# Everything behind the scans rearranged: last run written out, weights prepared earlier, mirrored frequencies summed ahead of the inverse transform, output in six steps, transfers over two queues

**Profiler page.** The page is one execution under the profiler, slowest core; times in us unless marked ns, Lnnn a source line. Parts: engine busy times, 40 slices in busy tenths (PEclk is TensorE's granted clock), DMA queues, the critical chain, the costliest instruction groups (busy, mean ns, idle before and its releaser), DMA issues. The chain is left out here.

```text
span 1164.6 us, 14595 instructions; the slowest of 8 cores (1155.7 to 1164.6 us)
## 1 busy us (share of the span) xinstructions
PE 922.5 (79%) x4558; PEld 343.3 (29%) x4558; DVE 901.6 (77%) x1225; ACT 715.7 (61%) x1405; POOL 676.0 (58%) x383
## 2 busy tenths in 40 slices
PE   1996888988988988988988965745379399969993
PEld 0331132221222222222222210100067255545541
DVE  4006999999999999999999999996357377726785
ACT  1465876786786786786786784542155345526774
POOL 2024787897897897897897887865520034300122
PEclk9998988998999999999999976876689899989997
DMA  9048768599489489589688588790365892193011
GB/s 237 6 99 234 202 189 220 136 243 224 132 241 227 139 231 235 148 223 220 172 222 212 147 234 201 183 250 4 86 200 167 182 206 115 81 182 63 1 55 55
DMA packets 82493, 192.33 MB, mean 165 GB/s; under 512 B 10560, under 2 KB 42432, under 8 KB 81104
## 3 DMA queue, kind: packets, MB, share of 16 engines
q1 hardware_dynamic: 79472, 176.95, 61.0%
q10 hardware_dynamic: 2944, 14.44, 3.4%
HBM read 155.71 MB, written 35.65 MB: 164 GB/s over the span
## 5 line engine op out<-in xcount | busy, mean ns | idle before, releaser
L874 POOL TENSOR_TENSOR p<-h,c_t 128x1024 f32<-128x1024 f32 x192 | 452.8, 2360 | 136.6 <-DVE h L865 125.6
L865 DVE TENSOR_TENSOR_SCAN h<-da,hst,ps_x 128x512 f32<-128x512 f32 x384 | 469.0, 1263 | 6.5 <-ACT hst L701 4.9
L857 DVE TENSOR_TENSOR ps_x<-ps_x,b_t 128x512 f32<-128x512 f32 x384 | 244.8, 683 | 89.4 <-PE ps_x L431 88.7
L710 ACT ACTIVATE da<-dtb,a_neg 128x512 f32<-128x512 f32 x384 | 255.3, 715 | 84.2 <-DVE h L865 46.8
L431 PE MATMUL ps_x<-dx_stack,xsel 128*128 128x512 bf16 x384 | 125.2, 411 | 88.1 <-DVE h L865 81.3
L431 PE MATMUL ps_y<-p,ysel 128*32 128x512 f32 x768 | 116.6, 684 | 4.9 <-POOL p L874 4.9
L431 PE MATMUL ps_pp<-early_delta,early_x 64*64 64x512 f32 (+1 forms) x756 | 104.2, 555 | 0.8 <-ACT early_delta L828 0.8
L1385 POOL TENSOR_TENSOR early_x<-early_x,mix_coef 128x384 f32<-128x384 f32 x33 | 33.0, 1000 | 106.6 <-DVE early_x L1361 106.6
L431 PEld LDWEIGHTS ps_x<-dx_stack,xsel 128*128 128x128 bf16 x384 | 23.9, 99 | 230.7 <-DVE h L865 117.1
L1483 POOL TENSOR_TENSOR b_out<-b_t,b_o 96x512 f32<-96x512 f32 x16 | 21.3, 1332 | 111.8 <-DVE b_o L1624 103.8
L431 PE MATMUL ps_pp<-early_delta,wm 128*128 128x512 f32 (+3 forms) x160 | 65.3, 668 | 6.6 <-ACT dt L805 4.4
(11 more groups left out here) (194 smaller groups left out, 1592.6 us busy)
## 6 DMA issues: line engine op xcount, KB each, us to landing
dtb<-dt_rows SPq DMA_DIRECT2D x192, 512.0 KB, 6.5
dx_rows<-dx_parts SPq DMA_DIRECT2D x24, 384.0 KB, 4.1
dx_stack<-dx_rows SPq DMA_DIRECT2D x72, 128.0 KB, 4.3
dt_rows<-dt SPq DMA_DIRECT2D x96, 64.0 KB, 6.8
b_at<-spectrum SPq DMA_DIRECT2D x6, 768.0 KB, 19.9
b_dd<-spectrum_back SPq DMA_DIRECT2D x12, 384.0 KB, 12.3
dft_fwd<-in_dft ACTq DMA_DIRECT2D x1, 4224.0 KB, 19.9
b_t<-bc_rows SPq DMA_DIRECT2D x8, 512.0 KB, 7.6
```

Of the source, the lines that this page charges most:

```text
L710: ins = nc.scalar.activation(da[:, sv % NDA, j, :], dtb[:, sv % NDT, j, :], ACT.Exp, scale=a_neg[:, 2 * sv + j:2 * sv + j + 1])
L857: nc.vector.tensor_tensor(bu[:, j, :], bu[:, j, :], b_t[:, par, b, :], ALU.mult)\
L865: ins = nc.vector.tensor_tensor_scan(h[:, s % NH, j, :], decay[:, j, :], bu[:, j, :], hst[:, 2 * s + j:2 * s + j + 1], ALU.mult, ALU.add)
L874: return nc.gpsimd.tensor_tensor(out, a, b, op)
```

**Timings so far.**

| what | before |
|---|---|
| median of 3 runs (lowest to highest) | 1169.86 us (1167.89 to 1224.2) |
| the profiled execution's own time | 1166.47 us |
| its span on the slowest core (8 cores: 1155.7 to 1164.6) | 1164.6 us |
| TensorE (PE) busy | 922.5 us, 79% |
| VectorE (DVE) busy | 901.6 us, 77% |
| ScalarE (ACT) busy | 715.7 us, 61% |
| GpSimd (POOL) busy | 676.0 us, 58% |
| DMA moved | 192.33 MB, 165 GB/s |

**Computes.**

```python
# x is (16, 96, 64, 64); 4096 tokens of 96 channels per image
x = x + conv_scan(group_norm(x))          # projections, convolutions, a selective scan (192 x 16 states), gates

t = tokens(x)
n = layer_norm(t)
h = relu(batch_norm1(n @ w1.T))           # 96 -> 192
X = fft(h, axis=tokens, norm="ortho")     # 4096 points for each of 192 channels
xr = relu(X.real * rd - X.imag * id + rb)
xi = relu(X.imag * rd + X.real * id + ib)
y = ifft(xr + 1j * xi, axis=tokens, norm="ortho").real
t = t + batch_norm2(y @ w2.T)             # 192 -> 96
t = t + q_linear(relu(q_linear(layer_norm(t), W1, b1)), W2, b2)   # 8-bit products, 16-bit sums, 96 -> 384 -> 96
```

**Modification.**

- Last run written out. The generic body no longer runs for the rest of the last run. In its place TensorE's `drain` sums the last four scan steps two by two, puts the matmuls that don't need the last tile ahead of it, and VectorE takes over the multiplications and reads PSUM in them, with no copy by ScalarE. The product by D opens the sum over states of each tile, where it closed it before. The wait for the store of the last result moves to the spectrum stage, and the last chunk is used from SBUF.
- Weights of the spectrum stage. They are loaded in the last run into a buffer that is free there, and are scaled, centred and zero-padded by the engines behind their last scan step; tokens share the memory of the scan states.
- Spectrum stage: three buffers for the hidden chunk in place of two, stores of 64 partitions in place of 32, and the last store on two queues.
- Mix stage: frequencies go in pairs (17 groups). ScalarE rectifies both parts in one instruction and turns the sign of Q's lower half, GpSimd adds P and Q, and TensorE does one inverse matmul for a frequency in place of two. The first load is on two queues.
- Output stage: steps of a chunk lie up to 6 iterations apart; ScalarE takes the exponential of each chunk by itself; the first load is on two queues.

```diff
 # scan_stage
-            for r in range(-2, RUNS + 1):
+            for r in range(-2, RUNS):
...
-        h = sb("h", [128, NH, 2, TC])
-        dtb = sb("dtb", [128, NDT, 2, TC])
+        h, dtb = (tokens[:, b, :, :].rearrange("p (u j) n -> p u j n", j=2) for b in range(2))
...
-                sp.wait_ge(stored, RUNS * 16 + 16)
...
+                def sum_last(sv, last):
+                    for unit in range(2):
+                        wait(pe, p_ready, (RUNS - 1) * UN + sv + unit + 1)
+                        for g in range(2 * unit, 2 * unit + 2):
+                            ins = mm(ps_y[32 * g:32 * g + 32, 1, :], ysel[:, sv % 8 // 2, :],
+                                     p[:, (sv + unit) % NPR, g % 2, :], False, last)
+                    ins.then_inc(y_summed, 1)
+
+                def drain():
+                    stand_apart(pe, passed)
+                    sum_last(UN - 4, False)
+                    pe.wait_ge(yz_ready, (RUNS - 1) * 3 + 2)
+                    wait(pe, h_ready, RUNS * UN - 1)
+                    mm(bank_a, wmo[:, 0:128], zs[:, 1, 0, :], True, False)
+                    mm(bank_b, wmo[:, 0:128], zs[:, 1, 1, :], True, False)
...
+                    sum_last(UN - 2, True)
+                    pe.wait_ge(yz_ready, RUNS * 3)
+                    mm(bank_a, wmo[0:64, 128:256], zs[0:64, 1, 2, :], False, True).then_inc(PEQ.sem, 1)
...
+                    pe.wait_ge(bn1_set, 5)
+                    pe.wait_ge(bn1_padded, 1)
+                    mm(w1_banks[0:C, 0:DI], bn1_tiles(early_bc)[2][0:C, :], bn1_tiles(early_bc)[1], True, True)\
+                        .then_inc(bn1_set, 1)
...
 # vector, behind its scans
+                wait(dve, da_ready, RUNS * UN)
+                nc.vector.memset(tokens[C:128, 1, :, :], 0.0)
+                wait(dve, y_summed, RUNS * (UN // 2))
+                wait_step(dve, AC, RUNS - 1, "zs2")
+                nc.vector.tensor_tensor(zs[:, 1, 2, :], ps_y[:, 1, :], zs[:, 1, 2, :], ALU.mult).then_inc(yz_ready, 1)
+                for n in range(3):
+                    wait_step(dve, PEQ, RUNS - 1, f"mo{n}")
+                    wait_step(dve, AC, RUNS - 1, f"gs{n}")
+                    nc.vector.tensor_tensor(gs[:, 1, n, :], (bank_a, bank_b, mo2)[n], gs[:, 1, n, :], ALU.mult)\
+                      .then_inc(GQ.sem, 1)
+                wait_step(dve, PEQ, RUNS - 1, "op1")
+                wait(dve, stored, RUNS * 16)
+                nc.vector.tensor_copy(ot[:, 1, :], op[1][0:C]).then_inc(ACQ.sem, 1)
...
 # gpsimd, behind its last product
+                tt(bn[:, 0, :], bn[:, 0, :], bn[:, 3, :], ALU.mult).then_inc(bn1_set, 1)
...
+                tt(bn[:, 1, :], bn[:, 1, :], bn[:, 2, :], ALU.subtract).then_inc(bn1_padded, 1)
...
+                nc.gpsimd.memset(tokens[C:128, 0, :, :], 0.0)

 # spectrum_in_stage
-        h0 = sb("b1_h0", [128, 2, 2, 2, DI])
+        h0 = sb("b1_h0", [128, 3, 2, 2, DI])
...
+            act.wait_ge(fcopied, B * 2 * NCH)
+            store_half(act, 1, LAST_STORES[-1], 1)

 # spectrum_mix_stage
+    GROUPS = [(0, 1), (2,)] + [(e, e + 1) for e in range(3, 33, 2)]
+    NG = len(GROUPS)
...
-        inv_q = sb("b2_inv_q", [128, NE, 128])
...
+            def rectify(g):
+                wait(act, pq_done, g + 1)
+                nc.scalar.activation(PQ[:, g % 2, :, 0:len(GROUPS[g]), :], PQ[:, g % 2, :, 0:len(GROUPS[g]), :], ACT.Relu)\
+                    .then_inc(rectified, 1)
+
+            def turn_sign(g):
+                wait(act, rectified, g + 1)
+                q = PQ[:, g % 2, 1, 0:len(GROUPS[g]), :]
+                nc.scalar.activation(q, q, ACT.Copy, scale=conj[:, 0:1]).then_inc(turned, 1)
...
-                    last = nc.tensor.matmul(od, inv[:, e, :], P[:, m, :], start=(e != 1), stop=(e == 1))
-                    if e >= 2:
-                        last = nc.tensor.matmul(od, inv_q[:, e, :], Q[:, m, :], start=False, stop=True)
-                    last.then_inc(inv_done, 1)
...
+            def inverse(g):
+                wait(pe, rectified if g == 0 else summed, 1 if g == 0 else g)
+                wait(pe, d_done, g)
...
+                        ins = nc.tensor.matmul(ps_d[:, n, 0:N2], inv[:, e, :], S[g % 2][:, n, :], start=True, stop=True)
+                ins.then_inc(inv_done, 1)
+
+            for g in range(NG + 3):
+                if g < NG:
+                    wait(pe, u_done, g)
+                    forward(g, 0)
+                    wait(pe, pq_done, g - 1)
+                    forward(g, 1)
+                if g >= 3:
+                    inverse(g - 3)
...
+            scale_u(0)
+            scale_v(0)
+            for g in range(NG):
+                if g + 1 < NG:
+                    scale_u(g + 1)
+                combine(g)
+                if g + 1 < NG:
+                    scale_v(g + 1)
...
+            def add_bias(g):
+                n = len(GROUPS[g])
+                wait(pool, u_done, g + 1)
+                nc.gpsimd.tensor_tensor(U[:, g % 2, 0:n, :], U[:, g % 2, 0:n, :], c3.to_broadcast([128, n, N2]), ALU.add)\
+                  .then_inc(biased, 1)
+
+            def add_up(g):
+                n = len(GROUPS[g])
+                wait(pool, turned, g)
+                wait(pool, inv_done, g - 1)
+                nc.gpsimd.tensor_tensor(S[g % 2][:, 0:n, :], PQ[:, g % 2, 0, 0:n, :], PQ[:, g % 2, 1, 0:n, :], ALU.add)\
+                  .then_inc(summed, 1)
+
+            for g in range(NG + 2):
+                if g < NG:
+                    add_bias(g)
+                if g >= 3:
+                    add_up(g - 2)

 # output_stage
-                at = chunk_behind(g, i, 5)
+                at = chunk_behind(g, i, 3)
...
                     nc.vector.tensor_tensor(xq[:, k % 2, :], tn[:, k % 4, :], lv[:, k % 4, :], ALU.mult, saturate=False)\
...
-                at = chunk_behind(g, i, 2)
+                at = chunk_behind(g, i, 1)
...
                     mm(ps_c[:, :], cen[:, :], t1[:, k % 8, :]).then_inc(centred, 1)
...
-                at = chunk_behind(g, i, 1)
+                at = chunk_behind(g, i, 0)
...
                     mm(ps_o[:, :], w2[:, 0, :], ysb[:, k % 2, 0, :], True, False)
...
-                    nc.scalar.activation(pair, pair, ACT.Exp, scale=-0.5).then_inc(exped, 2)
...
+                    nc.scalar.activation(lv[:, k % 4, :], lv[:, k % 4, :], ACT.Exp, scale=-0.5).then_inc(exped, 1)
...
-            chunk_steps(pe, step, 7)
+            chunk_steps(pe, step, 5)
```

More of the change, by code:

```diff
@@ L67, with bn1_tiles, scan_stage @@
 NPART = 3
-def scan_stage(nc, x, xn, w, dt_rows, dx_rows, bc_rows, delta, early_x, early_delta, early_in):
+def bn1_tiles(early_bc):
+    first, second = (early_bc[:, n, :, :].rearrange("p b n -> p (b n)") for n in range(2))
+    bn = first[:, 0:4 * DI].rearrange("p (r c) -> p r c", r=4)
+    w1 = first[0:C, 4 * DI:5 * DI]
+    cen, w1_cen = second[:, 0:C], second[:, C:C + DI]
+    f1 = second[:, 3 * C:3 * C + 256].rearrange("p (h m) -> p h m", h=2)
+    eps = second[:, 3 * C + 256:3 * C + 257]
+    return bn, w1, cen, w1_cen, f1, eps
+def scan_stage(nc, x, xn, w, dt_rows, dx_rows, bc_rows, delta, stored, tokens, early_bc, early_x, early_delta, early_in):
     with ExitStack() as ctx:
@@ L374, in body @@
                             sp.dma_start(early_x[0:C, at], x[0][:, at]).then_inc(early_in, 16)
+                        if r == RUNS - 1 and s == 18:
+                            wait(sp, u_ready, 2 * UN * r)
+                            stand_apart(sp, passed)
+                            wait(sp, p_ready, UN * r)
+                            bn, w1, cen, _, f1, _ = bn1_tiles(early_bc)
+                            for tile, src in ((bn, w["bn1"].to_broadcast([128, 4, DI])), (w1, w["w1"]),
+                                              (cen[0:C, :], w["centre"]), (f1[:, 0, :], w["dft1"]),
+                                              (f1[:, 1, 0:64], w["dft1"][:, 64:128]),
+                                              (f1[:, 1, 64:128], w["dft1"][:, 0:64])):
+                                sp.dma_start(tile, src).then_inc(bn1_in, 16)
                         if r == RUNS - 1 and s in EARLY_DELTA_AT:
@@ L574, in body @@
                                     wait_step(pe, AC, i1, "gs2")
+                            if quad == 0:
+                                for half in range(2):
+                                    at = slice(64 * half, 64 * half + 64)
+                                    mm(ps_y[at, (3 * pv + tile) % 2, :], ddiag[at, tile // 2, :], xs[at, pv, tile, :],
+                                       True, False)
                             wait(pe, p_ready, U - 3)
@@ L578, in body @@
                                 ins = mm(ps_y[32 * g:32 * g + 32, (3 * pv + tile) % 2, :], ysel[:, quad, :],
[L579 to L584, removed]
+                                         p[:, (sv + g // 2) % NPR, g % 2, :], False, quad == 3)
                             ins.then_inc(y_summed, 1)
@@ L996, in spectrum_in_stage, with store_half @@
```

(131 more changed lines are left out.)

273 lines of the change are left out of this document (119 added, 154 removed).

**Forecast.** Behind the scans, one chain after another sets the end while engines idle in the hand-overs. Savings of 27 (hand-over), 13 (mix), 4 (output) and 4 us (transfers) sum to 48 us, so 1122 us, range 1106 to 1142.

**After the run.** The edit saved 3.3% of the run time.

| what | before | after |
|---|---|---|
| median time | 1169.86 us | 1130.16 us (1128.16 to 1130.63, 4 runs) |
| ratio to before, 95% interval | | 0.9665 [0.9642, 0.9689] |
| the profiled execution's own time | 1166.47 us | 1128.16 us |
| its span on the slowest core | 1164.6 us | 1126.3 us |

The kernel is 3.35% faster, some 39 us. In some executions cores were granted a lower clock and the time was longer; ratios leave out those in which a whole die was slowed, and where two cores had such a clock in one that is left, that clock is given with its time.

What follows compares the result with a forecast made beforehand.

Steps and rivals of the forecast that it cites:

- Hand-over behind the scans: From last product on GpSimd to first spectral matmul: 42 us becomes about 15, so 27 us go.
- Mix stage: Mix stage: about 2.05 us a frequency in place of 2.58 gives back 17 us over 32 steps, less 4: 13 us.
- a series over GpSimd and ScalarE: Mix stage: pairs run through both engines in series at 6.5 us; with output-stage waits, 1185 us; chance of slower 0.03.
- the longer chain of the last pair: End of the mix stage: sign, sum and wider instructions take 4 us of the 17 us given back.
- Output stage: TensorE's 89 us of work stays; two steps fewer shorten the tail, but their work moves ahead: about 4 us.
- Transfers over two queues: Loads and stores at three hand-overs: perhaps 4 us won.
- the scans, which the forecast left as they are: The scan runs ahead of the hand-over to the spectrum stage: no change claimed.

**Why the prediction came out as it did.**

The kernel became 39 us faster (ratio 0.9665 [0.9642, 0.9689], 1130.16 us), and the main cause is the hand-over between the scans and the spectrum stage: 41.5 us from the last product of the scans to the first spectral matmul before, 12.9 us after. With this front alone, and the mix and output stages of before, the kernel took 1139.58 us (ratio 0.9752), 29 us less than before. The prediction was 1122 us, 48 us less, within 1106 to 1142. Direction and main cause were right; the sum was 9 us too large. The mix stage is 9 us short of its forecast; that this alone makes up the difference is luck, as the other terms and what was not foreseen are off by 2 to 5 us each and cancel.

**Hand-over behind the scans, forecast 27 us: 28.7 us.** The forecast took about 15 us for it in place of 42. On the slowest cores the written-out rest of the last run took 8.5 us from the end of the last product to the last copies, where the generic body took 21.4; the first matmul followed 1.5 us later, where it took 18.3. With the weights prepared in the stage again, the hand-over was 28.2 us and the time 1142.77 us in a single execution, 12.6 us more. Both halves matter.

**Mix stage, forecast 13 us: 4.0 us. This is the step that failed.** It took TensorE's three matmuls and GpSimd's two additions for the limit of a frequency, 2.05 us, and so 17 us for the loop. A pair took 4.43 us, 2.2 us a frequency, and the loop gave 11.8 us (82.4 to 70.5 us from the first forward matmul to the end of the last). The limit was a ring over the engines: ScalarE copied a finished pair out of PSUM only after it had rectified a later one and turned its sign, and the inverse matmuls of the next pair waited for that copy. One turn of the ring served two pairs and took 8.87 us. With the copy moved ahead of the rectification a pair took 3.87 us and the kernel 1121.6 to 1123.2 us, in ratio 0.9611 [0.9571, 0.9652]. 3.87 us for a pair is 1.94 us a frequency, less than the 2.05 us of the forecast, so GpSimd's additions were no limit either. The forecast named a series over GpSimd and ScalarE, 6.5 us a pair, as what could go wrong; a series it was, but over TensorE, VectorE and ScalarE, and at 4.43 us.

The other half of the miss is the end of the stage. The forecast gave the longer chain of the last pair 4 us; it cost 7.8 us (5.9 to 13.7 us from the end of the last forward to the end of the last inverse matmul). The last pairs go one by one through sums, rectification, sign and addition, and the granted clock was 0.70 there, against 0.96 in the loop. TensorE waited 1 to 2.6 us ahead of each of the last three groups of inverse matmuls; four matmuls took 2.90 us in the last two groups, which is the lower level of its clock (1.2 GHz), and 1.45 us in the loop, at 2.4 GHz. By these rows the clock is an estimated 2.9 us of the 7.8 (2.90 less 1.45, twice). No run took this end away; that chain and clock make up the 7.8 us is read from the trace alone.

**Output stage, forecast 4 us: 7.4 us.** The forecast let two steps fewer shorten the tail and took off the work that moves ahead of the last inverse transform. So it was: the time from the last inverse transform to the last result fell from 36.1 to 26.0 us, and the stretch ahead of it grew from 92.2 to 94.8 us (means of eight cores). It would have grown more, but before the change TensorE waited 2.3 to 3.9 us for the second load of the stage, with the first chunk transformed. After, the second chunk's transform starts no sooner (10.7 us after the stage's first load was issued, 10.8 before), but the first chunk's projection, in the same iteration now, stands in that wait, and no core shows idle time right ahead of the second chunk's transform. This wait was missing in the forecast. With the mix stage of before in both, the output stage took 121.1 us in the new form and 128.5 us in the old.

**Transfers over two queues, forecast 4 us at three hand-overs: no time won at the two that the traces show.** The forecast took this term from no row. The way from the spectrum stage's last matmul to the mix stage's first took 13.4 us before and 13.5 after, that from there to the output stage 7.6 and 8.0. In the second one the transfer did come sooner, but it no longer came last. Its four parts were issued in 0.86 us in place of 1.76 on the slowest cores, and were in 3.5 us after the first issue in place of 4.1 (means of eight cores). The Trainium skill says in "Trainium Kernel Development and Optimization", Key Constraints, that queues of several engines run on the same 16 DMA engines and that using several only saves the issue time; the 0.9 us less of issue and 0.7 us less to the landing are in line with that. But ScalarE, which issues half of the load now, starts its two table loads of 1.28 us behind that, and so VectorE's weights were ready 4.1 us after the first issue in place of 3.35. The output stage's first matmul waited for them, 4.2 us after the first issue, where it had been 4.3.

```profile
998.59 3.53 PE L1724 MATMUL b_ps_y<-b_idft,b_dd 128*96 128x128 f32 x16 [7.91 <-DVE b_bn L1659]
```

This line of TensorE's timeline after the change shows it, with 7.91 us of idle time that VectorE's `b_bn` ended; before, a DMA ended that idle time.

**Not foreseen.** The spectrum stage itself became 2.0 us shorter, and the scans, which the forecast left as they are, ended 2.7 us later in the mean of eight cores. The two nearly cancel. Why the scans end later was not tried.

**What to carry to other kernels.**

A chain that stands between two long stages is time of the whole kernel, whatever the engines' busy shares: look there first, and move weights and padding to where engines are idle anyway. Before a pipelined stage is priced by its busiest engine, follow one item once round all engines and back in the order of each engine's queue: the sum of that ring, divided by the items that it serves, can be longer than any engine's work. And try copying out a result that frees a buffer for another engine ahead of work for later items, not behind it: here this order brought 6.5 us in the loop. Look also at what else an engine has to do when it is given half of a transfer to issue.

**What the runs showed of the hardware that was not expected.**

Small products on VectorE took up to six times as long while GpSimd added tokens. Groups of instructions (line, engine, operation, count, busy us and mean ns) in the kernel before, while GpSimd summed tokens from 835.8 us on:

```profile
L1066 DVE TENSOR_TENSOR b_bn<-b_bn 128x192 f32<-128x192 f32 x1 | 2.0, 2042 | 0.0
L1065 DVE TENSOR_TENSOR b_w<-b_w,b_bn 96x192 f32<-96x192 f32 x1 | 1.9, 1931 | 0.0
```

The same instructions in the run with the weights prepared in the stage again, where GpSimd's sums came behind them:

```profile
L1128 DVE TENSOR_TENSOR early_bc<-early_bc 96x192 f32<-96x192 f32 x1 | 0.4, 355 | 0.0
...
L1129 DVE TENSOR_TENSOR early_bc<-early_bc 128x192 f32<-128x192 f32 x1 | 0.3, 346 | 0.0
```

1931 and 2042 ns beside GpSimd's additions, 355 and 346 ns without them. Each has both inputs in SBUF. The Trainium skill says in "SBUF — State Buffer", Who interferes with whom, that such an instruction of VectorE contends with one of GpSimd that reads SBUF, and that the ports the two share are an exclusive lock. The numbers agree: GpSimd's additions took 1.9 to 2.0 us each there, and each of the two products ended 0.2 us after one of them (841.70 and 843.66, behind 841.48 and 843.45). On core 5 of the same execution GpSimd's last addition ended at 844.03, and the second of these products, from 844.17 on, took 344 ns. The two lay, with a third product ahead of them, in the chain that leads to the first spectral matmul: the three took 5.0 us (838.62 to 843.66), and 1.0 us in the run with no addition beside them (828.08 to 829.10). So an estimated 4 us of the hand-over before the change were this wait.
